# Two-layer transformer on one core: query stores moved in the first layer's start; gate slots, output group and last group reordered in the second layer

## The edit

The sync engine issues the query stores of chunks 2 and 3 ahead of the value loads and the key stores, and each load of the first maxima behind the stores of one chunk. In the second layer the gates and ups have four slots in place of two, in the buffer that held the attention's probabilities; VectorE takes the sums of a tile group right behind its `add_proj`, and `add_y1(0, b)` goes ahead of the statistics' root for all batches but one; in the last group GpSimd mixes the numerator's products with the hidden products, and TensorE runs all down matmuls before it waits for the attention. The sigmoid table is loaded ahead of the last context copy.

```diff
-        hid1, silu1, up1 = two(BLK), two(), two()
+        hid1 = two(BLK)
+        silu1, up1 = probs[:, 0, :, :], probs[:, 1, :, :]
...
@@ sync
             load_a(0, 1)
             load_b(0, 1)
+            for c in range(2, 4):
+                for g in range(HG):
+                    store_q(sp, c, g)
             sp.wait_ge(v_ones, 3)
             sp.wait_ge(v_all_ready, 8)
...
             for b in range(1, B):
                 for g in range(HG):
                     store_k(b, g, k_stored[1])
-            for c in range(2, 4):
-                for g in range(HG):
-                    store_q(sp, c, g)
-            load_m(0, 0, 0)
             for c in range(4, STORED_FIRST):
                 for g in range(HG):
                     store_q(sp, c, g)
-            load_m(0, 0, 1)
+                load_m(0, 0, c - 4)
...
@@ gpsimd
                 for k in blocks:
                     n = BLK * c + k
-                    slot = (BLK * tc + k) % 2
+                    slot = n % GU_SLOTS[layer]
...
+            def weigh(b, tc, e):
+                c = 2 * b + tc
+                if e == 0:
+                    pool.wait_ge(scans, 3 * c + 3)
+                    wait(pool, attn_ready, c - 1)
+                dst, q, run = ((p1, s_q, c_kv), (p2, s_qn, c_kvn))[e]
+                nc.gpsimd.tensor_tensor(dst[:, tc, :], q[:, tc, :], run[:, tc, :], ALU.mult).then_inc(num_step, 1)
+
+            def sum_weighed(b, tc):
+                pool.wait_ge(num_step, 3 * (2 * b + tc) + 2)
+                nc.gpsimd.tensor_tensor(p1[:, tc, :], p1[:, tc, :], p2[:, tc, :], ALU.add).then_inc(num_step, 1)
+
             def numerator(b, tc):
-                c = 2 * b + tc
-                pool.wait_ge(scans, 3 * c + 3)
-                wait(pool, attn_ready, c - 1)
-                weigh(pool, nc.gpsimd.tensor_tensor, tc, p1, p2, (c_kv, c_kvn), num_step, 3 * c)
+                for e in range(2):
+                    weigh(b, tc, e)
+                sum_weighed(b, tc)
...
                 hidden(1, 2 * b + 1, 1, silu1, up1, hid1, range(1))
-                numerator(b, 1)
-                hidden(1, 2 * b + 1, 1, silu1, up1, hid1, range(1, BLK))
+                if is_last(b):
+                    for e in range(2):
+                        weigh(b, 1, e)
+                        hidden(1, 2 * b + 1, 1, silu1, up1, hid1, range(1 + e, 2 + e))
+                    sum_weighed(b, 1)
+                else:
+                    numerator(b, 1)
+                    hidden(1, 2 * b + 1, 1, silu1, up1, hid1, range(1, BLK))
...
@@ scalar
             def silu_and_up(layer, n, at, act_g, up):
-                slot = at % 2
-                wait(act, h_ready[layer], n - 1)
+                slot = n % GU_SLOTS[layer]
+                wait(act, h_ready[layer], n + 1 - GU_SLOTS[layer])
...
             pairs(exps)
+            load_table(ACT.Sigmoid)
             take_ctx(PAIRS - 1, 1)
-            load_table(ACT.Sigmoid)
...
@@ vector
+            def tile_sums(b, n):
+                dve.wait_ge(proj_added, 2 * b + n + 1)
+                for t in range(TPC * n, TPC * n + TPC):
+                    nc.vector.bn_stats(stats1[:, t, :], x1[:, t, :]).then_inc(bn_step, 1)
+
             def statistics(b):
-                dve.wait_ge(proj_added, 2 * b + 2)
-                for t in range(bt):
-                    nc.vector.bn_stats(stats1[:, t, :], x1[:, t, :]).then_inc(bn_step, 1)
                 dve.wait_ge(bn_step, bt * (b + 1))
...
             for n in range(2):
                 add_proj(0, n)
+                tile_sums(0, n)
...
             for n in range(2):
                 add_proj(1, n)
+                tile_sums(1, n)
...
             def mix(b):
-                if not is_first(b):
+                if is_last(b):
                     add_y1(0, b - 1)
...
                 divide(b, 0)
                 if b + 2 < B:
                     add_proj(b + 2, 0)
+                    tile_sums(b + 2, 0)
                 invert(b, 1)
                 divide(b, 1)
                 if b + 2 < B:
                     add_proj(b + 2, 1)
+                    tile_sums(b + 2, 1)
+                    add_y1(0, b)
                     statistics(b + 2)
                     normalise(b + 2)
...
@@ tensor, project(b, tc)
-                    pe.wait_ge(attn_ready, c + 1)
+                pe.wait_ge(attn_ready, c + 1)
+                for part in parts(b, tc):
+                    tiles = range(part.start, part.stop)
+                    bank = y_bank(part)
                     for n in tiles:
                         last = nc.tensor.matmul(ps[:, bank, n * D:(n + 1) * D], attn[:, tc, n * P:(n + 1) * P],
...
-GU_BANKS = (3, 2)
+GU_BANKS, GU_SLOTS = (3, 2), (2, 4)
```

More of the change, by code:

```diff
@@ L369, in b_bank @@
             return 5 + (4 * g + k) % 3
[L371 to L377, removed]
         def split_max(eng, ops, j):
```

## The program it belongs to

```python
x = L0_attn_hidden_states                      # (4, 1024, 128) f32
xn = layernorm(x)
x = x + L0_attn(xn) + ffn(xn)                  # softmax attention, 16 heads of 8, one shared key/value head
xn = layernorm(x)
x = x + L1_attn(xn) + ffn(xn)                  # linear attention with running sums, 64 heads of 2

def ffn(x):                                    # hidden size 384, int weights times 1/127
    return (silu(x @ wg.T) * (x @ wu.T)) @ wd.T

def L1_attn(x):                                # per head, D and d run over its 2 features
    q, k, v = heads(x @ Wq.T + bq), heads(x @ Wk.T + bk), heads(x @ Wv.T + bv)
    q, k = softmax(exp(beta) * q), softmax(exp(beta) * k)
    kv, kn = cumsum(k[..., :, None] * v[..., None, :]), cumsum(k)
    out = (q @ kv) / (q * kn).sum(-1)
    return out @ Wo.T + bo
```

## The kernel as it stood

| | |
|---|---|
| median of 3 runs | 840.07 us (839.55 to 840.55) |
| profiled execution, its own time | 841.75 us |
| its span in the profile | 839.9 us |
| PE busy | 808.0 us (96%) |
| DVE busy | 747.9 us (89%) |
| ACT busy | 684.8 us (82%) |
| POOL busy | 187.8 us (22%) |

### Its profile

One profiled execution on the slowest core, in us unless ns is written; L12 is line 12 of the kernel. 1 busy time (PEld: TensorE's weight loads), 2 busy tenths in 40 slices (PEclk: granted clock), 3 DMA queues, 4 the chain that ended last, 5 costly groups with the idle time before them and its releaser, 6 DMA issues.

```text
span 839.9 us, 17853 instructions
## 1 busy us (share of the span) xinstructions
PE 808.0 (96%) x7076; PEld 280.7 (33%) x7076; DVE 747.9 (89%) x913; ACT 684.8 (82%) x1258; POOL 187.8 (22%) x197
## 2 busy tenths in 40 slices
PE   8994999999999999999999999999999999979998
PEld 5551443222222222222222222222222233346665
DVE  7953998999999999999999999999999964798976
ACT  3752348999999999999999999999999988855762
POOL 3652462000110010001001000100110011387666
PEclk9997999999999999999999999999999999999999
DMA  4274021122141222304122230403232020110000
GB/s 141 54 149 99 23 68 37 25 51 62 23 94 38 52 52 64 68 17 94 37 52 52 63 65 20 103 5 75 51 64 51 5 78 26 43 59 29 25 26 26
DMA packets 38028, 45.43 MB, mean 54 GB/s; under 512 B 14580, under 2 KB 27124, under 8 KB 36408
## 3 DMA queue, kind: packets, MB, share of 16 engines
q1 hardware_dynamic: 36792, 42.25, 21.8%
q10 hardware_dynamic: 1152, 2.04, 0.8%
HBM read 26.15 MB, written 13.63 MB: 47 GB/s over the span
## 4 chain that ended last, share of the span: by engine, by line
PE 69%; DVE 20%; SPq 3%; ACT 2%; POOL 2%; issue 2%; DMA 1%; ACTq 0%; POOLq 0%; DVEq 0%
PE ps L1389 28%; PE ps L1372 25%; DVE negmax L1025 12%; PE ps L1217 5%; PE ps L1349 4%; PE ps L1229 2%; PE ps L1489 2%; SPq L435 1%; ACT probs L891 1%; DVE probs L971 1%; POOL arena L375 1%; POOL arena L676 1%; DVE arena L1140 1%; SPq L447 1%; PE ps L1314 1%
## 5 line engine op out<-in xcount | busy, mean ns | idle before, releaser
L1025 DVE TENSOR_REDUCE negmax<-ps 128x1 f32<-128x1024 f32 x512 | 585.6, 1215 | 40.3 <-PE ps L1349 40.2
L891 ACT ACTIVATE probs<-ps 128x512 f32<-128x512 f32 x1024 | 548.9, 596 | 33.4 <-PE ps L1372 12.3
L1389 PE MATMUL ps<-probs,v_st 128*32 128x256 f32 x4096 | 327.0, 391 | 3.9 <-ACT probs L891 3.7
L1372 PE MATMUL ps<-qb,kb 50*128 50x512 bf16 x1024 | 311.8, 381 | 0.2
L1349 PE MATMUL ps<-ka,qa 48*128 48x512 bf16 x980 | 301.7, 382 | 0.4
L1389 PEld LDWEIGHTS ps<-probs,v_st 128*32 128x32 f32 x4096 | 80.6, 108 | 216.3 <-ACT probs L891 203.4
L1372 PEld LDWEIGHTS ps<-qb,kb 50*128 50x128 bf16 x1024 | 64.8, 93 | 213.6 <-ACT probs L891 192.0
L386 POOL CAST nm_parts<-nm_turned 128x32 bf16<-128x32 f32 x30 | 6.8, 227 | 475.0 <-DVE nm_turned L1034 475.0
L1217 PE MATMUL ps<-xnT,wT 128*128 128x512 f32 x192 | 94.8, 618 | 13.3 <-ACT arena L779 12.3
L676 POOL TENSOR_TENSOR arena<-arena 128x512 f32<-128x512 f32 x48 | 63.6, 1335 | 60.2 <-ACT arena L781 60.2
L1349 PEld LDWEIGHTS ps<-ka,qa 48*128 48x128 bf16 x980 | 58.9, 93 | 24.8 <-issue 17.1
(11 more groups left out here) (110 smaller groups left out, 433.4 us busy)
## 6 DMA issues: line engine op xcount, KB each, us to landing
qa<-q_near SPq DMA_DIRECT2D x16, 256.0 KB, 4.2
qb<-q_near SPq DMA_DIRECT2D x16, 256.0 KB, 4.3
v_st<-arena SPq DMA_DIRECT2D x16, 256.0 KB, 4.0
qb<-nm_parts SPq DMA_DIRECT2D x256, 1.0 KB, 1.7
c_scr<-ctx_raw SPq DMA_DIRECT2D x16, 256.0 KB, 2.0
xres<-_attn_hidden_states_dram SPq DMA_DIRECT2D x8, 256.0 KB, 8.1
qa<-q_far SPq DMA_DIRECT2D x16, 128.0 KB, 4.2
qb<-q_far SPq DMA_DIRECT2D x16, 128.0 KB, 4.4
```

The costliest lines, as they stand in the source:

```text
L891: nc.scalar.activation(probs[:, g % 2, k, :], ps[:, b_bank(g, k), :], ACT.Exp).then_inc(exp_done, 1)
L1025: nc.vector.tensor_reduce(negmax[:, par, h // (HPG // 2), h % (HPG // 2), tt:tt + 1], ps[:, lo:hi + 1, :], AX.XY, ALU.max, negate=True).th ...
L1372: nc.tensor.matmul(ps[:, b_bank(g, k), :], kb[rows, par, kt * P:(kt + 1) * P], qb[rows, par, 4 * slot + k, :], start=True, stop=True).then ...
L1389: last = nc.tensor.matmul(ps[32 * q:32 * q + 32, ctx_bank[u], cols], v_st[:, par, kt, slot, :], probs[:, g % 2, q, cols], start=(u_g == 0 ...
```

## Forecast, written ahead of the run

TensorE was taken to set the pace until starved, with the attention between the two stretches untouched. Gains of 12 + 5.9 + 1 + 1.3 = 20.2 us gave 820.0 us, range 814.5 to 827.0.

## On the chip

The edit saved 2.2% of the run time.

The kernel after takes 822.92 us (822.85 to 823.26, 4 runs), the kernel before, timed beside it, 840.31 us (839.55 to 843.44, 4 runs): the medians are 17.4 us apart. The ratio, which is not taken from the medians, is 0.9781 with a 95% interval of 0.9763 to 0.9799; by it the gain would be 18.4 us. The profiled executions are 18.8 us apart in span (839.9 and 821.1), because the profiled execution of before, 841.75 us, was a slower one than its median.

What follows compares the result with a forecast made beforehand.

Steps and rivals of the forecast that it cites:

- four terms: Whole kernel: start 12 us, second layer's waits and clock 5.9, sigmoid table 1, end 1.3; together 20.2 us.
- The stall of the start: First stretch: TensorE's 10.50 us idle behind ScalarE's 13.17 us wait for chunk 2's stores was to go whole.
- The slow clock behind that stall: First stretch: about 1.5 us of lost clock was to be regained, making 12 us in all there.
- Two waits of the second layer: Second layer: TensorE's 1.37 us gate-slot and 2.86 us output-group waits go, with 1.65 us slow clock: 5.9 us.
- the earlier sigmoid table: Second layer: the table loads while TensorE finishes the last context, an estimated 1 us.
- a possible limit: Second layer: less gain if VectorE, which gains less than TensorE there, becomes the limit; no size given.
- The last group: End: down matmuls no longer behind the last numerator overlap GpSimd's last sum, an estimated 1.3 us of 3.9 us.
- The delayed value loads and key stores: Start: these transfers, issued later, serve later work; no cost was put on them.
- The forecast's rival: Start: delayed key stores and maxima's loads hold the first scores longer than 20 us saved, near 843 us; slower 0.03.
- the terms of the second layer: Second layer: 5.9 us for waits and clock, 1 us for the sigmoid table, 1.3 us for the end.

## Review

### Why the prediction was right in direction and near in size

The main cause of the 17.4 us is one wait in the start. ScalarE could not split a query chunk before an older chunk had been stored, the stores were issued behind the value loads and key stores, and TensorE stood idle for 10.5 us. With these stores moved alone the kernel took 829.0 us, about 12 us less than before; with everything else of the change kept and only the stores put back it took 836.8 us. The second cause, 5.2 us in the traces, is that VectorE empties an output bank before it works out the statistics' root: with that put back alone the kernel took 827.5 us, and the second layer was as long as before the change. About 1 us of it needs the four gate slots as well.

The forecast was 820.0 us, a gain of 20.2 us in four terms (840.07 less 20.2 is 819.9). Point by point:

- *The stall of the start goes whole, because the stores issued at 59.8 us land near 67.1 us, before TensorE runs dry at 69.1 us.* Right: ScalarE went on at 66.55 us and TensorE did not stop. The measured part is 10.55 us against the 10.5 forecast.
- *The slow clock behind that stall costs about 1.5 us.* Under-sized by half: it was 3.03 us. The estimate was carried over from 24 matmuls behind a stall of 2.86 us, by 4.33 us from the timeline less 2.68 us from the chain of waits (on the timeline alone it is 4.33 less 2.84, or 1.49 us); behind the stall of 10.5 us the granted clock stayed at half for 6.6 us. So the start gave 13.6 us and not 12. About 1 us of that also needed the new place of the maxima's loads, to which the forecast gave no price: with the old order of these loads ScalarE waited 2.75 us for a later chunk's stores.
- *Two waits of the second layer, 1.37 us for a gate slot and 2.86 us for the output bank, go together with 1.65 us of slow clock: 5.9 us; with 1 us for the earlier sigmoid table, 6.9 us.* This is the step that failed. These times did go from their places: the attention matmuls of the second output group start 32.18 us after the layer's first query where it was 38.89 us before, so 6.7 us were won up to there. (For the table the forecast named no row; the first gates start 6.89 us after the query and not 7.48, so 0.6 us lie ahead of them and not 1.) But TensorE then stood 1.55 us for VectorE's products, which come behind the root, so the value projection behind them starts 34.8 us after the first query where it was 39.8 us before: 5.0 us were won there, not 6.9. In batch 1 a wait of 0.92 us for the same bank went too, which no term had, but by the first output group of batch 2 the lead was 4.9 us again. The forecast added up TensorE's waits and did not ask when VectorE would be done; it named VectorE as a possible limit, but gave it no time. The products were late because GpSimd's addition of the bias held up two tiny instructions of the root, 2.04 and 1.20 us long; before the change they took 1.72 and 1.19 us beside the same addition, so this was there to be read. With that addition made to wait for the root, the kernel took 821.6 us, 1.3 us less than after the change.
- *The terms are not independent, either.* With two gate slots in place of four the kernel took 823.9 us, 1.0 us more, but the 1.38 us wait in batch 0 was absorbed completely by the wait for the products; the loss came a batch later. And with the output bank emptied behind the root, slots, table and the rest gave nothing together: TensorE waited 4.47 us in place of 2.86.
- *The last group gains 1.3 us, since the down matmuls no longer wait behind GpSimd's last numerator.* It gained 0.3 us: from GpSimd's first numerator product of the last batch to the end it took 23.69 us before and 23.40 us after. Only half of the down matmuls moved ahead: the other half wait for a bank whose emptying stands on VectorE behind a division that needs GpSimd's last sum. With the emptying put ahead of that division, the kernel took 821.85 us, and the second layer was 1.24 us shorter, close to the 1.3 forecast.
- *The delayed value loads and key stores serve later work and cost nothing.* Right: the first score of the attention started 13.58 us earlier, which is all of the idle time and slow clock that left, and from there to the second layer's first query it took 593.6 us in both traces. The forecast's rival, that these transfers hold the first scores back and the kernel ends near 843 us, did not come.

So one term was 1.6 us too small, and the terms of the second layer were together 3.0 us too large (8.2 against 5.2). That leaves 18.8 us in the traces and 17.4 us in the medians against the 20.2 forecast. The sum came nearer than the size of its errors because they partly cancel, which was luck. The main mechanism was right: TensorE's idle time in the start hung on the query stores.

### What to carry to other kernels

On a queue that issues in a fixed order, look for the transfer that another engine's buffer is waiting for, and put it ahead of those whose data is needed later; then look again, since the next transfer in line can be the next wait. Idle times of one engine may be added up only where the engine that it waits for next is early enough: follow that engine through the same stretch before summing. A bank, slot or buffer is freed by an instruction in some engine's order, and what stands ahead of that instruction decides, however short it is itself.

### What the runs showed of the hardware

A stall costs more than its idle time. Behind 10.5 us without matmuls, TensorE's granted clock stood at 0.50 for 6.6 us, and behind 4.47 us it stood at 0.50 for some 4.7 us, while with the stall of 10.5 us gone it was 1.00 from 60 to 79 us. The Trainium skill says on the page "TensorE: Matmul & The Clock Gate", section "What's actually happening", that the array's default state is throttled and that activity releases the throttle; the trace agrees, with 1.2 GHz directly behind both stalls and 2.4 GHz after.

A VectorE instruction on 8 columns that takes 0.17 us took 1.20 us while a GpSimd addition ran; it ended at 738.83 us, the addition at 738.79 us. The divisions on VectorE, which read two operands from on-chip memory, show it too: 0.69 us at 814.30 us with GpSimd idle, and 1.74 us at 731.14 us, where GpSimd's products ran beside it. The Trainium skill, page "SBUF — State Buffer", section "SBUF: two separate sides", calls the port pair that VectorE and GpSimd share an exclusive lock that is held for a whole instruction; these lengths, and the run in which GpSimd's addition was kept away, agree with that.

The times of one kernel spread less without the stalls: the kernel before ran from 839.57 to 845.8 us within ten runs, the kernel with the stores put back from 834.95 to 837.26 us, and the kernel after from 822.85 to 823.26 us. The time goes with the mean granted clock of each run: 0.994 at 839.57 us and 0.984 at 845.8 us, 0.994 at 834.95 and 0.990 at 837.26 us, and 1.00 in all four runs of the kernel after. Which stall makes the clock lower in one run than in another is not shown, since one run of each kernel has a trace.
